# Sparse attention computed for the chosen 560 (query, head) pairs of a sequence instead of for all 4096, with the outputs returned to their places by two one-hot products

### What does this kernel compute?

```
def _L0_attn_b_ref(x, Wq, bq, Wk, bk, Wv, bv, Wo, bo, sample_idx):
    ...
    q = _split_heads(x @ Wq.T + bq)
    k = _split_heads(x @ Wk.T + bk)
    v = _split_heads(x @ Wv.T + bv)
    scale = 1.0 / math.sqrt(D_HEAD)
    k_sample = k[:, :, sample_idx, :]
    scores_sample = jnp.einsum('bhqd,bhsd->bhqs', q, k_sample) * scale
    m = scores_sample.max(axis=-1) - scores_sample.mean(axis=-1)
    _, top_idx = jax.lax.top_k(m, TOP_U)
    context = jnp.broadcast_to(v.mean(axis=-2, keepdims=True), (b, NHEAD, l, D_HEAD))
    q_top = jnp.take_along_axis(q, top_idx[..., None], axis=2)
    scores_top = jnp.einsum('bhud,bhkd->bhuk', q_top, k) * scale
    attn = jax.nn.softmax(scores_top, axis=-1)
    out_top = jnp.einsum('bhuk,bhkd->bhud', attn, v)
    ...
    context = context.at[bi, hi, top_idx].set(out_top)
    out = context.transpose(0, 2, 1, 3).reshape(b, l, d)
    return out @ Wo.T + bo
```

### What does the change do?

The mask becomes a rank: for each (sequence, head) the chosen queries are numbered 1 to 35, all others 0. For each sequence the 35 x 16 = 560 (rank, head) pairs are laid out as 5 tiles of 112. A one-hot matrix of 256 queries x 560 pairs gathers the projected queries by matmul, as a high and a low part (`gather`); masking by head makes block-diagonal queries (`queries`), so that one float32 product of full 128 features gives 112 x 256 scores a tile (`scores`). VectorE takes the maxima, ScalarE the exponentials, one tile an instruction. The probabilities are transposed (`turn`), multiplied with the values of all heads and a column of ones (`values`), divided and masked by head (`divided`). A second one-hot matrix returns them to their queries in two passes, on a high and a low part (`context`). The values are projected from the input less its mean, and the mean of the values is added in `context` on ScalarE. Queries, keys and the mask loads no longer pass through DRAM, except for the ranks, of which each sequence has one broadcast load. The gate ahead of the attention is gone, and the sequences are unrolled in full.

```diff
@@ -38,6 +38,9 @@
 ROW = D + 2
 SPARE = 16
 GROUPS = 4
+ROWS = 112
+PICKS = TOP * HEADS
+TILES = PICKS // ROWS
 ORDER = [2, 3, 0, 1, 6, 7, 4, 5, 10, 11, 8, 9, 14, 15, 12, 13]
...
+        sqh = at("sqh", [P, 2, P], F32R, where=w)
+        sql = at("sql", [P, 2, P], F32R, where=w)
+        skt = at("skt", [P, 2, SEQ], where=w)
+        svx = at("svx", [P, 3, 2, D + 2], where=w)
+        soh = at("soh", [P, 2, PICKS], F32R, where=w)
+        soht = at("soht", [ROWS, 2, TILES, SEQ], F32R, where=w)
+        sqbd = at("sqbd", [P, PICKS], where=w)
+        spr = at("spr", [ROWS, TILES, SEQ], where=w)
+        spt = at("spt", [P, 2 * TILES, ROWS], where=w)
+        sobd = at("sobd", [ROWS, TILES, D], where=w)
+        sobh = at("sobh", [ROWS, TILES, D], F32R, where=w)
+        sobl = at("sobl", [ROWS, TILES, D], F32R, where=w)
+        sctx = at("sctx", [P, SEQ], where=w)
+        srr = at("srr", [ROWS, BATCH, SEQ], where=w)
+        sxc = at("sxc", [P, 2, SEQ], where=w)
...
@@ -464,6 +476,10 @@
             eng.drain().then_inc(phase_done, 1)
             passed(eng, n)
+        def score_bank(b):
+            return 2 + 3 * (b % 2)
...
-            def attention(e, probsparse):
...
@@ -705,13 +645,13 @@
             passed(sp, LN_B)
             sp.dma_start(idx_i[:], idx_d).then_inc(load_i, 16)
             sp.wait_ge(mask_ready, 1)
-            for h in range(2):
-                sp.dma_start(mask_d.rearrange("(g r d) n -> g r d n", g=2, d=DH)[h],
-                             mwork[:, h, :].unsqueeze(1).broadcast_to([P, DH, SEQ])).then_inc(mask_stored, 16)
-            sp.wait_ge(mask_stored, 16 * 2)
-            passed(sp, CHOOSE)
-            attention(0, True)
+            sp.dma_start(rank_d.rearrange("(g r) n -> r g n", g=2), mwork[:]).then_inc(mask_stored, 16)
+            sp.wait_ge(mask_stored, 16)
+            for b in range(BATCH):
+                if b >= 2:
+                    sp.wait_ge(rows_in[b % 2], 16 * (b // 2))
+                sp.dma_start(srr[:, b, :], rank_d[b * HEADS:(b + 1) * HEADS, :].unsqueeze(0)
+                             .broadcast_to([ROWS // HEADS, HEADS, SEQ])).then_inc(rows_in[b % 2], 16)
             experts(1)
             for c in range(NC):
                 sp.wait_ge(e_out, nth(e_out, routed_out(1, c)))
...
-            def attention(e, probsparse, part="middle"):
...
@@ -1408,6 +1183,119 @@
                         last = nc.tensor.transpose(ps[:, 6, (2 * g + qt) * P:(2 * g + qt + 1) * P],
                                                    mall[:, qt, 8 * g:8 * g + 8, :], ident[:])
                 last.then_inc(pe_step, 1)
+                pe.wait_ge(pool_step, cleared(LAYERS - 1) + 6)
+                nc.tensor.transpose(ps[0:ROWS, 3, 0:P], headrep[:].rearrange("p r h -> p (r h)"), ident[:])\
+                  .then_inc(sb_rank, 1)
+                pe.wait_ge(sb_mean, 1)
+                mm(ps[:, 4, 0:BATCH], T("wv"), xsum[:], start=True, stop=True).then_inc(sb_rank, 1)
+            def sparse():
+                def project_qk(b):
+                    pe.wait_ge(sb_ql, nth(sb_ql, b - 1))
+                    pe.wait_ge(sb_k, nth(sb_k, b - 1))
+                    for qt in range(2):
+                        at0 = b * SEQ + qt * P
+                        mm(ps[:, 0, qt * P:(qt + 1) * P], xa[:, at0:at0 + P], T("wq"), start=True, stop=True)
+                    mm(ps[:, 0, SEQ:CH], T("wk"), xa[:, b * SEQ:(b + 1) * SEQ], start=True, stop=True).then_inc(sb_qk, 1)
+                def project_v(b):
+                    pe.wait_ge(sb_xc, nth(sb_xc, b))
+                    pe.wait_ge(sb_vx, nth(sb_vx, b - 1))
+                    pe.wait_ge(sb_ctx, nth(sb_ctx, b - 3))
+                    for kt in range(2):
+                        last = mm(ps[:, 1, kt * P:(kt + 1) * P], sxc[:, b % 2, kt * P:(kt + 1) * P], T("wv"), start=True,
+                                  stop=True)
+                    last.then_inc(sb_v, 1)
+                def gather(b):
+                    s = score_bank(b)
+                    pe.wait_ge(sb_ql, nth(sb_ql, b))
+                    pe.wait_ge(sb_oh, nth(sb_oh, b))
+                    pe.wait_ge(sb_obd, nth(sb_obd, b - 2))
+                    for bank, at0, n in ((s, 0, 4 * ROWS), (s + 1, 4 * ROWS, ROWS)):
+                        for qt in range(2):
+                            mm(ps[:, bank, 0:n], sqh[:, qt, :], soh[:, qt, at0:at0 + n], start=qt == 0, stop=False)
+                            last = mm(ps[:, bank, 0:n], sql[:, qt, :], soh[:, qt, at0:at0 + n], start=False, stop=qt == 1)
+                    last.then_inc(sb_ga, 1)
+                def scores(b):
+                    s = score_bank(b)
+                    pe.wait_ge(sb_qbd, nth(sb_qbd, b))
+                    pe.wait_ge(sb_k, nth(sb_k, b))
+                    for t in range(TILES):
+                        last = mm(ps[0:ROWS, s + t // 2, (t % 2) * SEQ:(t % 2 + 1) * SEQ], sqbd[:, t * ROWS:(t + 1) * ROWS],
+                                  skt[:, b % 2, :], start=True, stop=True)
+                        if t in (1, 3, 4):
+                            last.then_inc(sb_sc, 1)
+                def turn(b):
+                    s = score_bank(b)
+                    for x in range(3):
+                        pe.wait_ge(sb_exp, nth(sb_exp, b, min(2 * x + 1, TILES - 1)))
+                        for j in range(4 * x, min(4 * x + 4, 2 * TILES)):
+                            t, kt = j // 2, j % 2
+                            last = nc.tensor.transpose(ps[:, s + x, (j % 4) * ROWS:(j % 4 + 1) * ROWS],
+                                                       spr[:, t, kt * P:(kt + 1) * P], ident[0:ROWS, 0:ROWS])
+                        last.then_inc(sb_pt, 1)
+                def values(b):
+                    s = score_bank(b)
+                    pe.wait_ge(sb_ptc, nth(sb_ptc, b, 2))
+                    pe.wait_ge(sb_vx, nth(sb_vx, b))
+                    for t in range(TILES):
+                        for kt in range(2):
+                            last = mm(ps[0:ROWS, s + t // 2, (t % 2) * SEQ:(t % 2) * SEQ + D + 1], spt[:, 2 * t + kt, :],
+                                      svx[:, b % 3, kt, 0:D + 1], start=kt == 0, stop=kt == 1)
+                    last.then_inc(sb_o, 1)
+                def context(b, bank=1):
+                    pe.wait_ge(sb_obl, nth(sb_obl, b))
+                    pe.wait_ge(sb_oht, nth(sb_oht, b))
+                    pe.wait_ge(hd_ao, nth(hd_ao, LAYERS * BATCH + b - 1))
+                    if b == 0:
+                        pe.wait_ge(sb_vx, nth(sb_vx, 2))
+                    for t in range(TILES):
+                        mm(ps[:, bank, 0:SEQ], sobh[:, t, :], soht[:, b % 2, t, :], start=t == 0, stop=False)
+                        last = mm(ps[:, bank, 0:SEQ], sobl[:, t, :], soht[:, b % 2, t, :], start=False,
+                                  stop=t == TILES - 1)
+                    last.then_inc(sb_cx, 1)
+                def out(b, bank=1, at0=0):
+                    pe.wait_ge(sb_ctx, nth(sb_ctx, b))
+                    if b + 3 < BATCH:
+                        pe.wait_ge(sb_vx, nth(sb_vx, b + 3))
+                    mm(ps[:, bank, at0:at0 + SEQ], T("wo", 0, D), sctx[:], start=True, stop=True).then_inc(sb_out, 1)
+                project_qk(0)
+                project_v(0)
+                pe.wait_ge(mask_ready, 1)
+                for g in range(2):
+                    for qt in range(2):
+                        last = nc.tensor.transpose(ps[:, 2, (2 * g + qt) * P:(2 * g + qt + 1) * P],
+                                                   mwork[:, g, qt * P:(qt + 1) * P], ident[:])
+                last.then_inc(sb_rank, 1)
+                for b in range(BATCH + 1):
+                    if b < BATCH:
+                        gather(b)
+                    if b >= 1:
+                        turn(b - 1)
+                    if b + 1 < BATCH:
+                        project_qk(b + 1)
+                    if b >= 2:
+                        context(b - 2)
+                    if b < BATCH:
+                        scores(b)
+                    if b + 1 < BATCH:
+                        project_v(b + 1)
+                    if b >= 1:
+                        values(b - 1)
+                    if b >= 2:
+                        out(b - 2)
+                return lambda: context(BATCH - 1, 7), lambda: out(BATCH - 1, 7, SEQ)
             gate(pe, SETUP)
             norm(0, res, ready=lambda c: pe.wait_ge(chunk_in[c], 16), hooks={"apart": None})
@@ -1442,13 +1330,9 @@
             gate(pe, LN_B)
             pe.wait_ge(load_t, (LAYERS + 1) * 16)
             choose()
-            gate(pe, CHOOSE)
-            all_of(attention(0, True, "begin"))
-            attention(0, True)
-            last = attention(0, True, "end")
-            norm(11, res, ready=lambda c: pe.wait_ge(hd_ao, nth(hd_ao, LAYERS * BATCH + c * 2 + 1)),
-                 hooks={**routers(11), (0, 0): last[0], (0, 1): last[1], (0, 2): last[2], (0, 3): last[3],
```

(248 more changed lines are left out.)

381 lines of the change are left out of this document (8 added, 373 removed).

### What did one profiled run look like?

The page is one execution under the profiler, slowest core; times in us unless marked ns, Lnnn a source line. Parts: engine busy times, 40 slices in busy tenths (PEclk is TensorE's granted clock), DMA queues, the critical chain, the costliest instruction groups (busy, mean ns, idle before and its releaser), DMA issues.

```text
span 2837.6 us, 54843 instructions
## 1 busy us (share of the span) xinstructions
PE 2305.9 (81%) x16484; PEld 1499.6 (53%) x16484; DVE 1764.7 (62%) x2930; ACT 1718.1 (61%) x2667; POOL 708.0 (25%) x984
## 2 busy tenths in 40 slices
PE   6978889978888987888997888969756699997885
PEld 4544446644444744444664444547654477764575
DVE  4567756657774656774765777566323678866642
ACT  6447778637777745777754777855432156665452
POOL 0122320012221012231002232117563100002754
PEclk8969999978999996999996999989877799997997
DMA  2033320023330013331003332051321233315133
GB/s 108 16 104 95 102 58 7 8 77 92 113 91 8 9 40 94 103 106 32 15 0 90 101 102 80 7 83 49 114 72 36 74 95 101 97 57 87 50 115 125
DMA packets 137830, 199.55 MB, mean 70 GB/s; under 512 B 15680, under 2 KB 91968, under 8 KB 137408
## 3 DMA queue, kind: packets, MB, share of 16 engines
q1 hardware_dynamic: 128448, 178.45, 22.4%
q0 software_dynamic: 9216, 19.02, 1.9%
HBM read 98.04 MB, written 96.76 MB: 69 GB/s over the span
## 4 chain that ended last, share of the span: by engine, by line
PE 49%; DVE 13%; issue 12%; POOL 9%; DMA 8%; ACT 5%; SPq 2%; DVEq 1%; POOLq 1%; ACTq 0%
PE ps L1054 7%; PE ps L1079 6%; DVE hmx L2114 5%; POOL slot_scratch L2580 5%; POOL back_scratch L2585 4%; DMA hqk<-hmt 4%; PE ps L822 2%; PE ps L786 2%; PE ps L792 2%; PE ps L899 2%; PE ps L935 2%; ACT hrow L1666 1%; DMA hqk<-hqk_scratch 1%; PE ps L737 1%; PE ps L921 1%
## 5 line engine op out<-in xcount | busy, mean ns | idle before, releaser
L2114 DVE TENSOR_REDUCE hmx<-ps 128x2 f32<-128x512 f32 x768 | 507.2, 689 | 222.0 <-PE ps L1054 218.2
L1645 ACT ACTIVATE hpt<-ps 128x1024 f32<-128x1024 f32 x512 | 520.1, 1021 | 63.5 <-PE ps L1066 62.9
L1054 PE MATMUL ps<-hqk 24*128 24x256 f32 x2048 | 308.6, 360 | 151.6 <-DVE hmx L2114 100.1
L1054 PEld LDWEIGHTS ps<-hqk 24*128 24x128 f32 x2048 | 198.3, 210 | 366.0 <-DVE hmx L2114 259.1
L1079 PE MATMUL ps<-hpt,hvx 128*32 128x256 f32 x4096 | 305.9, 421 | 16.0 <-ACT hpt L1645 15.5
L1066 PE MATMUL ps<-hqk 26*128 26x256 f32 x2048 | 276.0, 352 | 2.5 <-ACT hpt L1645 1.7
L1666 ACT ACTIVATE hrow<-ps 128x512 f32<-128x512 f32 x256 | 151.9, 594 | 206.3 <-PE ps L1054 206.3
L2122 DVE TENSOR_REDUCE hmx<-hrow 128x2 f32<-128x512 f32 x256 | 176.1, 688 | 45.2 <-ACT hrow L1666 35.7
L1066 PEld LDWEIGHTS ps<-hqk 26*128 26x128 f32 x2048 | 165.1, 200 | 26.6 <-ACT hpt L1645 22.4
L2585 POOL DMA_INDIRECT back_scratch<-ys,xslot x160 | 153.3, 958 | 85.0 <-issue 47.6
L1079 PEld LDWEIGHTS ps<-hpt,hvx 128*32 128x32 f32 x4096 | 114.1, 116 | 113.6 <-ACT hpt L1645 27.7
(11 more groups left out here) (307 smaller groups left out, 5540.8 us busy)
## 6 DMA issues: line engine op xcount, KB each, us to landing
hqk_scratch<-hqks SPq DMA_DIRECT2D x64, 768.0 KB, 3.2
hqk<-hqk_scratch SPq DMA_DIRECT2D x256, 192.0 KB
qk_scratch<-qks SPq DMA_DIRECT2D x16, 768.0 KB, 3.3
slot_scratch<-filler SPq DMA_DIRECT2D x10, 1040.0 KB, 17.4
xslot<-slot_scratch SPq DMA_DIRECT2D x20, 520.0 KB, 4.1
yback<-back_scratch SPq DMA_DIRECT2D x32, 256.0 KB, 4.4
k<-qk_scratch SPq DMA_DIRECT2D x16, 384.0 KB
qv<-qk_scratch SPq DMA_DIRECT2D x64, 96.0 KB
```

Of the source, the lines that this page charges most:

```text
L1054: return mm(ps[:, o % 2, qt * SEQ:(qt + 1) * SEQ], hqk[r][32 * g:32 * g + 24, j, 0, qt * P:(qt + 1) * P], hqk[r][32 * g:32 * g + 24, j, 1, ...
L1645: A(hpt[:, j, g:g + 2, :, :], ps[:, 2 + g:4 + g, :], ACT.Exp, scale=QSCALE).then_inc(hd_exp, 1)
L2114: V.tensor_reduce(hmx[:, r, :, 4 * g + j], ps[:, o % 2, :].rearrange("p (t k) -> p t k", t=2), AX.X, ALU.max).then_inc(hd_max[o % 2], 1)
```

### How long did it take before?

| what | value |
|---|---|
| median of 3 runs | 2832.89 us (2831.81 to 2837.01) |
| the profiled execution | 2839.22 us |
| its span | 2837.6 us |
| TensorE matmul, busy over the span | 2305.9 us, 81% |
| VectorE | 1764.7 us, 62% |
| ScalarE | 1718.1 us, 61% |
| GpSimd | 708.0 us, 25% |
| mean granted TensorE clock | 0.9 of full |

### Did it help?

Faster: a run takes 4.6% less time than it did.

The changed kernel takes 2705.91 us (median of 10 runs, 2697.75 to 2710.84) against 2834.41 us (median of 10 runs, 2828.97 to 2855.36). The ratio is 0.9538, 95% interval 0.9517 to 0.9559: 128.5 us or 4.6% faster. The forecast was 2748 us with a range of 2722 to 2778. The direction held; the gain was 128.5 us where 85 us had been worked out.

A forecast was written before the change was run, and what follows sets the result against it. TensorE was taken to bound the attention: 12.4 us, with hand-overs 13.2 us a sequence. Start 6 us, 16 x 13.2 = 211 us and drain 9 us put the norm 87 us earlier, less some 2 us: 2748 us, range 2722 to 2778.

The forecast's parts named there:

- TensorE sets the new pace: Changed attention stage: TensorE's 12.4 us a sequence paces it; VectorE's 9.4 us and ScalarE's some 6 us fit beside it.
- The price of TensorE's instructions: Changed attention, per sequence: instructions at 0.16 to 0.21 us each, from gather to output, sum to 12.4 us.
- Hand-overs of 0.8 us a sequence: Changed attention: hand-overs between engines lift a sequence from TensorE's 12.4 us to 13.2 us.
- a drain: End of the attention stage: 9 us to drain after sixteen sequences, before the next norm starts near 2468.
- The start of the stage and the choice: Before the first sequence 6 us in place of 19 us; in the choice some 2 us go back.
- the sum over the inputs: In the choice, ahead of the attention: an added operation that gives back some 2 us of the gain.
- The way to end slower: Attention: many hand-overs let TensorE fall to half its clock, over 22 us a sequence, about 2895 us; chance of slower 0.05.
- What set the old pace: Old attention's steady part: TensorE paces 17.8 us a sequence; VectorE's 16 reductions fill only 10.2 us of it.

### Why the time fell by more than the prediction said

The main cause of the outcome: a sequence of the sparse attention takes 11.10 us instead of 17.83 us, and sixteen of them 107.7 us less, of a stage that went from 312.2 to 185.5 us. TensorE executes 70 instructions a sequence instead of 154, and its busy time falls from 16.97 to 9.73 us, VectorE's from 14.29 to 8.74, ScalarE's from 11.44 to 5.50. Another 11.8 us come from the start of the stage, where the operands no longer travel through DRAM (17.9 us from the mask to the first product, now 6.1 us). The other 7 us are the filling and draining of the pipeline.

**TensorE sets the new pace: right in the main.** In each sequence it runs 9.30 us without a gap and then waits for the division on VectorE, by its place in the order and not by VectorE's total. With 1.32 us more of VectorE's work in each sequence the period stayed at 11.11 us. With the return's second pass left out, five products that take 0.58 us in the chain, it fell by 0.57 us, and the 0.83 us of VectorE that went with them gave nothing. VectorE was estimated at 9.4 us and has 8.74, ScalarE at 6 and has 5.5.

**The price of TensorE's instructions: wrong, and this is the step that failed.** The forecast added up TensorE's instructions to 12.4 us a sequence, and they take 9.74 us. Term by term, forecast and measured: scores 2.1 and 2.16 and output 0.4 and 0.44, which were priced by streamed columns, hold; so does the gather, 1.4 and 1.44, but only because its four instructions of 448 columns took more than the price of one (0.20 us, the first 0.45) and its four of 112 columns less (about 0.1 us); projections 1.8 and 1.33, transposes 1.6 and 0.99, the two-pass return 1.8 and 1.16, value products 3.3 and 2.22. The latter four were priced by the busy time of a group over its count, 0.16 to 0.18 us an instruction. That quotient has the latency at the end of each short burst in it: in the old kernel such instructions came in bursts of two or four. Its own trace had the shorter price:

```profile
2424.13 0.66 PE L947 MATMUL ps<-ident,oraw 128*128 128x128 f32 x4
2424.54 0.73 PE L921 MATMUL ps<-qv,k 98*128 98x256 f32 x4
2425.10 0.64 PE L899 MATMUL ps<-k,qv 96*128 96x256 f32 x4
2425.58 0.62 PE L947 MATMUL ps<-ident,oraw 128*128 128x128 f32 x4
```

Four transposes (L947) are busy for 0.66 us, but the next group starts 0.41 us after them, 0.10 us an instruction and not 0.16; four products of the fp32r kind (L899) are busy for 0.64 us and followed after 0.48 us, 0.12 us and not 0.18. In the changed kernel's unbroken stream the distance from one to the next was 0.111 us in the value products (20 in 2.22 us) and 0.099 us in the transposes (10 in 0.99 us). For the value products, the largest miss, the price by columns would have held too: 0.21 us for 256 columns is 0.106 us for 129, an estimate of 2.1 us for twenty. (As the forecast had it, 20 x 0.17 is 3.4 and not 3.3 us.) The Trainium skill says, in Perfetto Trace Analysis, Identifying the Most-Contended Engine, that the busy share of matmuls is not a good measure of how close a kernel is to the roofline, because the instructions are pipelined and look smaller in the trace. The pipelining is in this trace, but here an instruction looks larger than its share of the time: one of the value products is on record with 273 ns, and the next starts 111 ns later.

**Hand-overs of 0.8 us a sequence: too small, and the wrong kind.** The forecast took VectorE's waits for slack, and 0.8 us of small hand-overs on top of TensorE. In fact TensorE idles 1.36 us in each sequence, in one place: the gather needs the PSUM banks that the division of the sequence two before it still reads, and the division starts only when all value products are done. With the division started bank by bank the period fell from 11.10 to 10.32 us and the kernel took 2691.4 us instead of 2705.9 us. The sum that the forecast should have had is 9.74 + 1.36 = 11.10 us, against the 13.2 us that it had: the instructions were 2.7 us too dear and the wait 0.6 us too small, so the second error hid part of the first. From the first gather to the norm it was 211.2 + 9 = 220.2 us by the forecast, and 179.3 us in the trace: 40.9 us of the 43.5 us that were missed. The fifteen distances from the first gather to the last are 35.8 us of that (198 us forecast, 162.2 us in the trace, the first of them only 7.2 us long). The end is the other 5.1 us: from the last gather to the norm the forecast had a full period and a drain, 22.2 us, and the trace has 17.1 us.

**The start of the stage and the choice: near.** Six us were forecast from the start of the mask's last step to the first gather, in place of 19 us, and 7.0 us were measured in place of 18.8 us. Some 2 us were to go back in the choice for the sum over the inputs. The operation takes 4.42 us, and the choice became 1.1 us longer; in the old kernel VectorE waited 3.6 us for GpSimd at that place.

**The way to end slower did not come about.** The forecast gave 0.05 to a slower kernel, through TensorE falling to half its clock. Ahead of the first gather it did stand idle for 14.3 us, had four transposes, and stood idle for 2.2 us; the first gather then ran at a granted clock of 0.50 of full, the level of 1.2 GHz, its products of 448 columns 0.37 us apart instead of 0.20. In the second sequence (2242 to 2253 us) and after it the granted clock is 1.00, the level of 2.4 GHz, and the waits of 1.36 us did not bring it down. The price named for that case, about 2895 us, was also not the sum of its terms: 12.4 us raised to 22 us is 9.6 us a sequence, which leads from 2748 to 2902 us.

**What set the old pace: told by the forecast too simply.** It named TensorE as the pace, and VectorE as not bounding. With 4.0 us of VectorE's work taken out of a sequence of the old kernel the period fell from 17.83 to 17.02 us; with half of the columns of the product for the maxima taken out as well, to 16.75 us; with half of the value products, 2.0 us of TensorE's stream, taken out alone, to 16.58 us. No single relief came back in full, and TensorE's gave back the most for what it took. So the pace hung on TensorE's order and on hand-overs to VectorE; ScalarE was not tried. How the 17.83 us divide between them stays open. The changed kernel takes from all three engines at once; that it needed all three to gain its 6.73 us is not shown, as no run separated them.

### What carries over to other kernels?

Price a new stream of matmuls by the distance between starts inside an unbroken run, not by a group's busy time over its count, which carries the latency of every burst's end; here that alone made four terms 2.8 us too large in a sum of 12.4. The kernel that is there already has such distances in its trace, from the start of one group to the start of the next. Then follow each PSUM bank from its last reader to its next writer, across the engines: a wait of this kind is added to the busiest engine's sum, however much idle time the other one has (1.36 us here, with VectorE busy 8.74 of 11.10 us), and it shrinks when the reader starts on the part of the data that is ready (by 0.78 us here). In the old stage, with three engines busy for 64, 80 and 95% of the period, work taken from one of them came back only in part.

### What did the runs show of the hardware?

Below 256 columns a product of the fp32r kind with weights of its own did not get cheaper. In the gather the instructions of 112 columns follow one another at 0.11 us, as do those of 256 columns in the return (0.11 to 0.12 us), and those of 448 columns at 0.20 us. Halving the product for the old maxima from 256 to 128 columns left four of them at 0.49 us (0.48 us before). All of these load 128 weight columns, which makes the load the likely cause; no run changed the number of weight columns alone. It is not a price of every instruction: the old value products, of 256 columns with a load of 32 weight columns, follow one another at 0.063 us (16 in 1.00 us), though these also write to a quarter of the partitions each. The Trainium skill, in TensorE: Matmul & The Clock Gate, LDWEIGHTS (loading the stationary operand), has the load take the number of weight columns over 1.2, in nanoseconds, an estimate of 107 ns for 128 columns. The spacing of 0.11 us agrees, though a single load is on record with 0.18 to 0.19 us; the float32 transposes, which load 128 columns as well, are 0.099 us apart, below that estimate, and there the measurement decides.

The recorded duration of one instruction is another thing. The rows of the kernel after for three forms, from 2260 to 2400 us (instructions by line and shape, busy time, mean ns of one):

```profile
L1251 PE MATMUL ps<-svx,spt 128*112 128x129 f32 x259 | 30.7, 273 | 0.0
...
L1263 PE MATMUL ps<-soht,sobl 112*128 112x256 f32 x63 | 15.1, 279 | 0.0
...
L1219 PE MATMUL ps<-soh,sql 128*128 128x112 f32 x26 | 6.5, 274 | 0.0
```

The mean of one instruction is 273 ns in the value products, 279 ns for 256 columns of the return and 274 ns for 112 of the gather: the recorded duration tells as little of the spacing as the quotient did.
